# A graph network of four layers: count items of 4 destinations by 196 low parts in place of 8 by 392

## The chip, the cores and the metric

The kernel runs on one core of a Trainium2 chip. The time is device microseconds (us) of that core, from the profiler's or the runtime's clock; three runs of the kernel before gave 7007.84, 7017.1 and 7025.17 us, so the median is 7017.1 us. One more execution was profiled; it took 7010.0 us, and the rows below come from it.

## The reference

Four graph layers follow each other on 6250 nodes with 64 features and 200000 edges, which come sorted by destination. Each layer normalises `x`, takes `h = max(layernorm(x), 0)` and adds its result to `x`:

```python
x = x + L0(h, edges, edge_attr_16)   # attention over incoming edges: segment softmax, segment sum
x = x + L1(h, edges)                 # 4 steps: neigh = segment_sum(emb[dst], src); emb = relu(base + neigh @ W2.T)
x = x + L2(h, edge_attr_64, edges)   # relu of a product per edge, segment sum
x = x + L3(h, edges)                 # 2 hops: h = segment_sum(norm * h[src], dst); with self loops
```

L1 and L3 use the edges alone, without any value per edge. So both are products with one matrix that holds, for each destination and source, how many edges join them.

## The kernel before

Nodes are padded to NP = 6272 (49 tiles of 128), edges to 1568 chunks of 128. The program is a row of stages, each with its own buffers and semaphores, and each engine's instructions stand in the order in which they are written; no scheduler moves them.

**The count matrix.** `A` lies in HBM as `[NW * P, LO]` in bf16, which read as `[n, HI * LO]` is one row of 6272 counts for each destination. A source is split as `source = high * LO + low`, and with `WIN` destinations in a window the 128 rows of one tile are (destination in the window, high part). An *item* is one chunk of edges met with one window: `ohv` is a one-hot matrix of the row (128 edges by 128 rows), `ohl` one of the low part (128 edges by LO), and TensorE multiplies them into PSUM (`pc`, L578). A second product (L581) adds the tile of the item before it, `acc`, where both items have the same window. ScalarE copies the result to the next `acc` in a ring (`count`, L802). SyncE then takes each item in turn (L541 to L543): it loads one value of `flush` into a register, waits for the copy, and issues a store of `acc` to the rows of `A` that the value names; for an item that isn't the last of its window the value lies outside `A`, and the whole transfer is skipped by its bounds check. Each window is stored once.

**The items' place.** The items are cut in two halves (`CH = 2`, c = 0 and 1), worked side by side. They lie inside the loop of the attention layer (`edge_loop`, stage `att`). A turn of this loop has 8 tiles t of 7 chunks of edges, 28 turns in all. In the first 7 tiles of a turn (`t < CB`) each tile has CJ items of each half, interleaved over m with the matmuls that expand the rows of `xe` (L597). VectorE makes `S` (L665), then the one-hots of the tile (`items`, L674 and L677), then the scores (L685 to L692). GpSimd gathers rows of `tab_l` by one indirect DMA per chunk (L562), 1568 of them. ScalarE also issues the loads of each tile (L751, L752, L759) and copies sums out (L792). `count` waits for the store that used its slot of the ring a tile earlier (`s_st`).

**Ahead of it** the stage `items` (`item_columns`, L1387 on) works out which chunk and window each item has, gathers their destinations and sources in IT tiles of 128 items, and makes the columns `vals`, `lo` and `flush`. **Behind it** layer 1 reads `A` by columns (L1539, L1608), and layer 2 reads it by rows and transposes it for layer 3 (L933).

Sizes before: WIN 8, HI 16, LO 392, NW 784, items 2351 (2352 with one of padding), IT 19, CI 1176 items in a half, CJ 6.

Of the kernel before, what the change touches and what calls it, by code (L numbers as in the profile page):

```python
# [9 lines left out]
ALU = mybir.AluOpType  # L10
# [15 lines left out]

WIN = 8
HI = P // WIN  # L30
LO = NP // HI
NW = NP // WIN
ITEMS = NCH + NW - 1
IT = (ITEMS + P - 1) // P
CH = 2
CI = 1176
CJ = 6
CB = 7
CR = 6
NI = CH * CI  # L40
BIG = 3.0e38
GB, GQ = 28, 7
# [404 lines left out]
def edge_loop(nc, g):  # L447
# [7 lines left out]
    with Stage(nc, "att") as st:  # L455
# [58 lines left out]
        pt = st.ps("pt", [P, 512])  # L514
# [19 lines left out]
        with st.block() as block:  # L534

            @block.sync
            def _(sp):
# [9 lines left out]
                for c in range(CH):  # L547
                    for b in range(CR):
                        sp.wait_ge(s_st[c][b], 16 * (CI // CR))

# [18 lines left out]
            @block.tensor  # L569
            def _(pe):  # L570
                def item(i, t, c, m):
                    n = i * (CB * CJ) + (t * CJ + m)
                    h = t % 2
                    if m == 0:
                        pe.wait_ge(s_oh[c], i * (2 * CB) + (2 * t + 2))
                    if not known(n, 2):
                        pe.wait_ge(s_acc[c], n + (-1))
                    nc.tensor.matmul(pc[c][m % 2][:, 0:LO], ohv[c][h][:, m, :, 0], ohl[c][h][:, m // 2, :, m % 2],  # L578
                                     start=True, stop=False)
                    wait_reuse(pe, s_acc[c], n)  # L580
                    nc.tensor.matmul(pc[c][m % 2][:, 0:LO], ohv[c][h][:, m, :, 1], acc[c][(m - 1) % CR][:, :],  # L581
                                     start=False, stop=True).then_inc(s_mm[c], 1)

                def attributes(i, t):
                    k = t % NQ
                    n = i * SL + t
                    if not known(n, 2):
                        pe.wait_ge(s_t1, n - 1)
                    pe.wait_ge(s_ea[k], i * (16 * R) + (16 * (t // NQ) + 16))
                    nc.tensor.matmul(pl[k % 2][:, 0:GQ * D], ea[k][:, :], we[:, :], start=True, stop=False,  # L590
                                     skip_group_check=True)
                    pe.wait_ge(s_S, n + 1)
                    pe.wait_ge(s_xe[k], i * (16 * R) + (16 * (t // NQ) + 16))

                def expand(t, j):
                    k = t % NQ
                    mm = nc.tensor.matmul(pl[k % 2][:, j * D:(j + 1) * D], S[t // NQ][:, k * GQ + j, :], xe[k][:, j, :],  # L597
                                          start=False, stop=j == GQ - 1, skip_group_check=True)
                    if j == GQ - 1:
                        mm.then_inc(s_pl, 1)  # L600

                def scores(b, s):
                    wait_reuse(pe, s_xb, b)
                    pe.wait_ge(s_L, b + 1)
                    nc.tensor.transpose(LT, L[s][:, :, :].rearrange("p h c -> p (h c)"), g.ident[:, :]).then_inc(s_LT, 1)

                def back(b):
                    pe.wait_ge(s_exp, b + 1)
                    nc.tensor.transpose(pt[:, P:P + GH], ex[:, :], g.ident[0:GH, 0:GH])
                    nc.tensor.transpose(pt[:, P + GH:P + 2 * GH], top_[:, :], g.ident[0:GH, 0:GH]).then_inc(s_back, 1)  # L610

                def sums(b, s, q, js):
                    n = b * NQ + q
                    if js[0] == 0:
                        wait_reuse(pe, s_ev, n)
                        pe.wait_ge(s_exm, b + 1)
                        pe.wait_ge(s_msg, n + 1)
                    for j in js:
                        mm = nc.tensor.matmul(pm[:, j * W0:(j + 1) * W0], S[s][:, q * GQ + j, :],  # L619
                                              msg[:, q * GQ + j, :], start=True, stop=True)  # L620
                    if js[-1] == GQ - 1:
                        mm.then_inc(s_sum, 1)

                def turn(i):
                    for t in range(SL):
                        s, k = divmod(t, NQ)
                        b = i * R + s
                        first, second = not known(b, 1), not known(b, 2)
                        if k == 1 and first:
                            scores(b - 1, 1 - s)  # L630
                        for m in range(CJ):
                            if t < CB:
                                for c in range(CH):
                                    item(i, t, c, m)
                            if m == 0:
                                attributes(i, t)
                            expand(t, m)
                            if m == CJ - 1:
                                expand(t, GQ - 1)
                            if k == 2 and m == 1 and first:  # L640
                                back(b - 1)
                            if k == 3 and first and m in (0, 1, 3, 4):
                                sums(b - 1, 1 - s, m // 3, range(0, 4) if m % 3 == 0 else range(4, GQ))
                            if k < 2 and second and m in (0, 1):
                                sums(b - 2, s, 2 + k, range(0, 4) if m == 0 else range(4, GQ))

                turns(pe, TURNS, turn)
                for q in (2, 3):
                    sums(LAST - 1, (LAST - 1) % R, q, range(GQ))
                scores(LAST, LAST % R)  # L650
                back(LAST)
                for q in range(NQ):
                    sums(LAST, LAST % R, q, range(GQ))
# [723 lines left out]
def item_columns(nc, g, st0):  # L1377
# [6 lines left out]
    with Stage(nc, "items") as st:  # L1384
        last_i = st.sb("last_i", [P, NCH], I32)
# [12 lines left out]
        lor = st.sb("lor", [P, IT, P])  # L1398
        cur, near = (st.sb(k, [P, IT * P]) for k in ("cur", "near"))
        end = st.sb("end", [1, 2])  # L1400
        pt = [st.ps(f"pt{k}", [P, 4, P]) for k in range(2)]
        s_l, s_d, s_io, s_t, s_tc, s_w, s_b, s_e = (st.sem(k) for k in
                                                    ("l", "d", "io", "t", "tc", "w", "b", "e"))
# [2 lines left out]
        with st.block() as block:  # L1406
# [19 lines left out]
            @block.vector  # L1426
            def _(dve):
                v = nc.vector
                step = InOrder(dve, s_d)
                dve.wait_ge(s_l, 16)  # L1430
                dve.wait_ge(s_io, 2)

                step(v.tensor_scalar(last_i[:, :], last_i[:, :], 3, None, ALU.logical_shift_right))
                step(v.tensor_tensor(key[:, :], last_i[:, :], ci[:, :], ALU.add))
                step(v.tensor_copy(item[:, :], icol[:, :]))
                for t in range(IT):
                    step(v.tensor_scalar(junk[:, :], key[:, :], item[:, t:t + 1], 0.0, ALU.is_lt, ALU.add,
                                         accum_out=chunk[:, t:t + 1]))
                step(v.tensor_copy(chunk_i[:, :], chunk[:, :]))
                step(v.tensor_tensor(win[:, :], item[:, :], chunk[:, :], ALU.subtract))  # L1440
                step(v.memset(end[:, 0:1], -1.0))
                step(v.memset(end[:, 1:2], OUTSIDE))
                dve.sem_inc(s_go, 1)
        with st.block() as block:
# [16 lines left out]
            def _(dve):  # L1461
                v = nc.vector
                step = InOrder(dve, s_d, IT + 7)
# [12 lines left out]
                for k, to in enumerate((g.vals[:, :, 0], g.lo[:, :])):  # L1476
                    for n, r in enumerate(range(0, IT, 4)):
                        m = min(4 * P, NI - r * P)
                        dve.wait_ge(s_t, k * 5 + n + 1)
                        v.tensor_copy(to[:, r * P:r * P + m],  # L1480
                                      pt[(k * 5 + n) % 2][:, :, :].rearrange("p k e -> p (k e)")[:, 0:m]).then_inc(s_tc, 1)
                dve.wait_ge(s_b, 32)
                step(v.tensor_tensor(near[:, :], cur[:, :], near[:, :], ALU.is_equal))
                for c in range(1, CH):
# [13 lines left out]
            @block.tensor  # L1498
            def _(pe):
                for k, a in enumerate((rkr, lor)):  # L1500
                    pe.wait_ge(s_d, IT + 7 + 8)
                    for n, r in enumerate(range(0, IT, 4)):
                        if k * 5 + n >= 2:
                            pe.wait_ge(s_tc, k * 5 + n - 1)
                        for q in range(min(4, IT - r)):
                            mm = nc.tensor.transpose(pt[(k * 5 + n) % 2][:, q, :], a[:, r + q, :], g.ident[:, :])
                        mm.then_inc(s_t, 1)


# [546 lines left out]
```

## Time and profile before

| what | value |
|---|---|
| median of three runs | 7017.1 us |
| profiled execution, its own time | 7010.0 us |
| its span, first to last instruction | 7008.2 us |
| stage `items` and the constants behind it | about 556 to 706 us of the span |
| stage `att`, first gather to last store of the join | 709.2 to 3169.5 us |
| GpSimd busy in the whole span | 3937.1 us |
| granted clock of TensorE, mean | 0.738 |

The busy time of an engine doesn't count instructions of its queue. SyncE computes nothing, so it has no line of busy time; its loads of registers and its issues of DMAs are seen in the views of the queue alone, where it is called SP.

### The profile page before, as it was taken

The page shows a single profiled execution, that of the slowest core. Times are in us where ns is not written, and L with a number is a line of the kernel's source. Part 1 is how long each engine was busy: PE and PEld are TensorE (multiplying, and loading weights), DVE is VectorE, ACT ScalarE, POOL GpSimd, SP SyncE. Part 2 cuts the span into 40 slices and gives each one's busy share as a digit, 9 for nine tenths or more (in the row PEclk, how much of TensorE's full clock was granted, in tenths as well). Part 3 has the DMA queues.
Part 4 walks back from the last instruction along what each step waited for, and adds up shares of the span by engine and source line. Part 5 has one row for each costly group of instructions (what it writes and reads, how often), then busy time and mean ns, then how long its engine had stood idle before and what let it go on. Part 6 is the DMA issues. An engine that isn't in the chain of part 4 may idle for free. (4 is left out here: it accounts for less than half of the span.)

```text
span 7008.2 us, 115532 instructions
## 1 busy us (share of the span) xinstructions
PE 4953.6 (71%) x35142; PEld 4206.3 (60%) x35142; DVE 3131.2 (45%) x3916; ACT 1792.0 (26%) x3844; POOL 3937.1 (56%) x3496
## 2 busy tenths in 40 slices
PE   0041788888888888871299977777787777861698
PEld 0040455555555555550299977777777777760698
DVE  2585777777777777761722121111111111112422
ACT  0000455555555555540000002222222222220000
POOL 0273787888888888875000007777777777765000
PEclk9955888888888888885599985555555555555898
DMA  7011455555555555541299956666666666651796
GB/s 316 19 33 46 141 150 152 148 148 150 147 148 149 148 150 152 148 134 38 89 369 362 368 178 195 204 200 199 197 204 201 204 200 199 200 171 25 290 386 233
DMA packets 661030, 1260.27 MB, mean 180 GB/s; under 512 B 173453, under 2 KB 467662, under 8 KB 635160
## 3 DMA queue, kind: packets, MB, share of 16 engines
q1 hardware_dynamic: 382552, 725.95, 30.0%
q10 hardware_dynamic: 166656, 412.78, 17.0%
q0 software_dynamic: 111424, 117.64, 8.1%
q14 instruction: 319, 2.61, 0.1%
q8 instruction: 79, 1.29, 0.1%
HBM read 926.24 MB, written 487.07 MB: 202 GB/s over the span
## 5 line engine op out<-in xcount | busy, mean ns | idle before, releaser
L562 POOL DMA_INDIRECT att_gl<-tab_l,att_ix x1568 | 1947.8, 1242 | 487.6 <-issue 461.2
L1035 POOL DMA_INDIRECT sum_gl<-tab_l,sum_ixs x1568 | 1552.8, 990 | 561.2 <-issue 502.4
L802 ACT ACTIVATE att_acc<-att_pc 128x392 bf16<-128x392 f32 x2352 | 1086.2, 496 | 1399.3 <-PE att_pc L581 1251.1
L578 PE MATMUL att_pc<-att_ohl,att_ohv 128*128 128x392 bf16 x2352 | 856.8, 364 | 274.9 <-DVE att_ohl L677 274.6
L989 PE MATMUL sum_pm<-sum_msg,sum_S 128*128 128x64 f32 x3136 | 680.6, 409 | 443.9 <-ACT sum_msg L1012 443.6
L581 PE MATMUL att_pc<-att_acc,att_ohv 128*128 128x392 bf16 x2352 | 848.6, 361 | 162.2 <-ACT att_acc L802 158.3
L989 PEld LDWEIGHTS sum_pm<-sum_msg,sum_S 128*128 128x128 f32 x3136 | 652.9, 318 | 478.6 <-issue 478.5
L959 DVE TENSOR_TENSOR sum_t<-sum_pb,sum_gl 128x512 f32<-128x512 f32 x196 | 135.5, 691 | 1664.0 <-DMA sum_gl<-tab_l,sum_ixs 1457.7
L971 PE MATMUL sum_pb<-sum_wbs,sum_ea 64*128 64x64 f32 x3136 | 694.5, 419 | 25.6 <-DMA sum_ea<-in_ea64T 25.6
L971 PEld LDWEIGHTS sum_pb<-sum_wbs,sum_ea 64*128 64x128 f32 x3136 | 676.1, 329 | 37.2 <-DMA sum_ea<-in_ea64T 25.8
L597 PEld LDWEIGHTS att_pl<-att_xe,att_S 128*128 128x128 f32 x3136 | 577.1, 207 | 157.4 <-issue 134.6
L1646 PE MATMUL l_pn<-l_E,l_a 128*128 128x192 bf16 x7203 | 603.9, 247 | 12.0 <-DVE l_E L1517 12.0
L1646 PEld LDWEIGHTS l_pn<-l_E,l_a 128*128 128x128 bf16 x7203 | 596.3, 98 | 14.0 <-issue 12.2
L578 PEld LDWEIGHTS att_pc<-att_ohl,att_ohv 128*128 128x128 bf16 x2352 | 306.2, 130 | 400.4 <-DVE att_ohl L677 294.7
L581 PEld LDWEIGHTS att_pc<-att_acc,att_ohv 128*128 128x128 bf16 x2352 | 243.8, 104 | 493.6 <-ACT att_acc L802 435.4
L677 DVE TENSOR_TENSOR att_ohl<-att_c_lo,cnt_lo 128x2352 bf16<-128x2352 f16 x392 | 538.6, 1374 | 0.0
L597 PE MATMUL att_pl<-att_xe,att_S 128*128 128x64 f32 x3136 | 526.3, 264 | 0.0
L619 PE MATMUL att_pm<-att_msg,att_S 128*128 128x69 f32 x3136 | 512.5, 313 | 13.0 <-ACT att_o L792 11.1
L219 POOL MEMSET tab_hT<- 1x6272 f32 x2 | 10.6, 5318 | 892.7 <-POOLq L209 892.7
L1002 ACT ACTIVATE sum_at<-sum_pt 128x512 bf16<-128x512 f32 (+1 forms) x637 | 306.7, 594 | 737.2 <-PE sum_pt L981 737.2
L619 PEld LDWEIGHTS att_pm<-att_msg,att_S 128*128 128x128 f32 x3136 | 470.4, 228 | 20.4 <-issue 15.5
L1881 PE MATMUL l_pn<-l_E,l_at 128*128 128x192 bf16 x4802 | 404.7, 248 | 58.0 <-DVE l_E L1517 58.0
(310 smaller groups left out, 5355.1 us busy)
## 6 DMA issues: line engine op xcount, KB each, us to landing
A<-att_acc SPq DMA_DIRECT2D x2352, 98.0 KB
l_a<-A SPq DMA_DIRECT2D x147, 1568.0 KB, 8.8
l_at<-AT SPq DMA_DIRECT2D x98, 1568.0 KB, 8.4
att_dall<-in_dst ACTq DMA_DIRECT2D x224, 448.0 KB
sum_dall<-in_dst SPq DMA_DIRECT2D x196, 512.0 KB, 4.8
sum_a<-A SPq DMA_DIRECT2D x49, 1568.0 KB
AT<-sum_at ACTq DMA_DIRECT2D x49, 1568.0 KB, 6.8
tot<-att_o ACTq DMA_DIRECT2D x56, 1022.0 KB
```

The lines of the kernel that those rows point to most:

```text
L562: nc.gpsimd.indirect_dma_start(out=gl[s][:, c, :], out_offset=None, in_=g.tab_l, in_offset=bass.IndirectOffsetOnAxis(ap=ix[s][:, c:c + 1], ...
L578: nc.tensor.matmul(pc[c][m % 2][:, 0:LO], ohv[c][h][:, m, :, 0], ohl[c][h][:, m // 2, :, m % 2], start=True, stop=False)
L581: nc.tensor.matmul(pc[c][m % 2][:, 0:LO], ohv[c][h][:, m, :, 1], acc[c][(m - 1) % CR][:, :], start=False, stop=True).then_inc(s_mm[c], 1)
L597: mm = nc.tensor.matmul(pl[k % 2][:, j * D:(j + 1) * D], S[t // NQ][:, k * GQ + j, :], xe[k][:, j, :], start=False, stop=j == GQ - 1, skip ...
L619: mm = nc.tensor.matmul(pm[:, j * W0:(j + 1) * W0], S[s][:, q * GQ + j, :], msg[:, q * GQ + j, :], start=True, stop=True)
L677: v.tensor_tensor(ohl[c][h][:, :, :, :], spread(c_lo2[:, :, :].unsqueeze(1), [P, CJ // 2, LO, 2]), spread(g.lo[:, bass.ds(n0, CJ)].rearran ...
L802: nc.scalar.activation(acc[c][m][:, :], pc[c][m % 2][:, 0:LO], ACT.Copy).then_inc(s_acc[c], 1)
L971: mm = nc.tensor.matmul(pb[s][:, j, :], ea[s][:, j * P:(j + 1) * P], wbs[:, :], start=True, stop=True)
L989: mm = nc.tensor.matmul(pm[s][:, j, :], S[s][:, j, :], msg[s][:, j, :], start=True, stop=True)
L1035: nc.gpsimd.indirect_dma_start(out=gl[s][:, j, :], out_offset=None, in_=g.tab_l, in_offset=bass.IndirectOffsetOnAxis(ap=ixs[s][:, j:j + 1] ...
L1646: mm = nc.tensor.matmul(pn[k][q // 2][:, q % 2 * 3 * D:(q % 2 + 1) * 3 * D], a[c][:, t, q * P:(q + 1) * P], E3[p % 2][:, c * PIECE + t, :] ...
L1881: mm = nc.tensor.matmul(pn[s][:, 0:3 * D], at[s][:, q * P:(q + 1) * P], E3[hop][:, q, :], start=(q == 0), stop=(q == NT - 1))
```

## The change

WIN goes from 8 to 4. From it follow HI 32, LO 196, NW 1568, 3135 items (3136 with one of padding), and IT 25. CI becomes 1568, CJ 8, and the ring CR 8. An item's one-hot of the row keeps 128 columns, that of the low part has 196. The matrix `A` has the same bytes in the same order, since `NW * LO` is the same. In a tile with items there are now 8 pairs of items; the seven matmuls of L597 stand behind the first seven.

```diff
-WIN = 8
+WIN = 4
 HI = P // WIN
 LO = NP // HI
 NW = NP // WIN
 ITEMS = NCH + NW - 1
 IT = (ITEMS + P - 1) // P
 CH = 2
-CI = 1176
-CJ = 6
+CI = 1568
+CJ = 8
 CB = 7
-CR = 6
+CR = 8
 NI = CH * CI
@@ edge_loop, tensor @@
                             if m == 0:
                                 attributes(i, t)
-                            expand(t, m)
-                            if m == CJ - 1:
-                                expand(t, GQ - 1)
+                            if m < GQ:
+                                expand(t, m)
@@ item_columns @@
+        NB = len(range(0, IT, 4))
...
-                step(v.tensor_scalar(last_i[:, :], last_i[:, :], 3, None, ALU.logical_shift_right))
+                step(v.tensor_scalar(last_i[:, :], last_i[:, :], 2, None, ALU.logical_shift_right))
...
-                        dve.wait_ge(s_t, k * 5 + n + 1)
+                        dve.wait_ge(s_t, k * NB + n + 1)
```

The other edits of `item_columns` put NB for the number 5 in the same way.

On SyncE, stage `att`: the queue where the first tile's items of the first turn end and the second tile's begin. `cnt_flush` is the list of rows, `acc0` and `acc1` are the rings of the two halves with the slot behind them. Before:

```order
L541 TENSOR_LOAD cnt_flush
L543 ISA [waits att_acc0]
L543 DMA A<-att_acc0_5 128x392
L541 TENSOR_LOAD cnt_flush
L543 ISA [waits att_acc1]
L543 DMA A<-att_acc1_5 128x392
L541 TENSOR_LOAD cnt_flush
L543 ISA [waits att_acc0]
L543 DMA A<-att_acc0_0 128x392
```

Now, at the end of the first tile:

```order
L541 TENSOR_LOAD cnt_flush
L543 ISA [waits att_acc0]
L543 DMA A<-att_acc0_7 128x196
L541 TENSOR_LOAD cnt_flush
L543 ISA [waits att_acc1]
L543 DMA A<-att_acc1_7 128x196
L541 TENSOR_LOAD cnt_flush
L543 ISA [waits att_acc0]
L543 DMA A<-att_acc0_0 128x196
```

The three steps of one item are the same, with half the columns; the slot starts again after 16 items instead of 12, and the rows of slots 6 and 7 are new.

On TensorE, the same place, the last pair of items of a tile and the first of the next. Before:

```order
L578 MATMUL att_pc0_1<-att_ohl0_0,att_ohv0_0 128x392 [waits att_acc0]
L581 MATMUL att_pc0_1<-att_acc0_4,att_ohv0_0 128x392 [waits att_acc0]
L578 MATMUL att_pc1_1<-att_ohl1_0,att_ohv1_0 128x392 [waits att_acc1]
L581 MATMUL att_pc1_1<-att_acc1_4,att_ohv1_0 128x392 [waits att_acc1]
L597 MATMUL att_pl0<-att_xe0,att_S0 128x64 x2
L578 MATMUL att_pc0_0<-att_ohl0_1,att_ohv0_1 128x392 [waits att_acc0,att_oh0]
```

Now:

```order
L597 MATMUL att_pl0<-att_xe0,att_S0 128x64
L578 MATMUL att_pc0_1<-att_ohl0_0,att_ohv0_0 128x196 [waits att_acc0]
L581 MATMUL att_pc0_1<-att_acc0_6,att_ohv0_0 128x196 [waits att_acc0]
L578 MATMUL att_pc1_1<-att_ohl1_0,att_ohv1_0 128x196 [waits att_acc1]
L581 MATMUL att_pc1_1<-att_acc1_6,att_ohv1_0 128x196 [waits att_acc1]
L578 MATMUL att_pc0_0<-att_ohl0_1,att_ohv0_1 128x196 [waits att_acc0,att_oh0]
```

Each product has half the columns, a tile has 32 of them instead of 24, and the last expanding matmul of a tile now stands ahead of the last pair of items.

## Rows read from the trace of the kernel before

**Rows 1.** The page: the span.
```profile
span 7008.2 us, 115532 instructions
```

**Rows 2.** Groups by form, 700 to 3600 us: busy, mean ns | idle before, releaser.
```profile
L562 POOL DMA_INDIRECT att_gl<-tab_l,att_ix x1568 | 1947.8, 1242 | 487.6 <-issue 461.2 <-DMA att_ix<-in_src_cols 13.6 <-DVE att_msg L714 12.8
L802 ACT ACTIVATE att_acc<-att_pc 128x392 bf16<-128x392 f32 x2352 | 1086.2, 496 | 1399.3 <-PE att_pc L581 1251.1 <-issue 109.2 <-ACT att_o L792 18.1
L581 PE MATMUL att_pc<-att_acc,att_ohv 128*128 128x392 bf16 x2352 | 848.6, 361 | 162.2 <-ACT att_acc L802 158.3 <-issue 0.7
L677 DVE TENSOR_TENSOR att_ohl<-att_c_lo,cnt_lo 128x2352 bf16<-128x2352 f16 x392 | 538.6, 1374 | 0.0
L674 DVE TENSOR_TENSOR att_ohv<-att_c_row,cnt_vals 128x1536 bf16<-128x1536 f16 x392 | 373.2, 952 | 0.0
L792 ACT ACTIVATE att_o<-att_pm 128x483 f32<-128x483 f32 x224 | 128.4, 573 | 150.5 <-PE att_pm L619 148.3 <-issue 2.2
```

**Rows 3.** Tile `att_gl`: gathers (min/median/max ns, first and last start), then who waited for it.
```profile
L562 POOL DMA_INDIRECT att_gl<-tab_l,att_ix x1568: 940/947/6252, 709.2 to 3133.8; - x196
  DVE att_t L685: 59.6, 18
```

**Rows 4.** Waits of the SP queue, 720 to 3130 us: total, times, longest.
```profile
SPq L543 <- ACT att_acc L802: 433.5, 271, 10.5
```

**Rows 5.** Timeline of SP: start, length, and how many issues merged; four windows.
```profile
718.54 2408.95 SPq L543 DMA_DIRECT2D A<-att_acc  x2352
2114.23 5.34 SPq L543 DMA_DIRECT2D A<-att_acc  x8
2116.95 0.34 SPq L543 DMA_DIRECT2D A<-att_acc  x1
2116.95 0.98 SPq L543 DMA_DIRECT2D A<-att_acc  x2
```

**Rows 6.** Lines L541 and L543 on SP: ns min/median/max, first and last start.
```profile
L541 SPq TENSOR_LOAD <-cnt_flush x2352: 260/269/986, 706.7 to 3126.7; - x196
L543 SPq DMA_DIRECT2D A<-att_acc x2352: 73/78/361, 718.5 to 3127.2; - x196
```

**Rows 7.** DMA in 717 to 3140 us: queue, packets, MB, share of 16 engines.
```profile
q10 hardware_dynamic: 116982, 226.54, 29.6%
q0 software_dynamic: 50027, 51.33, 11.3%
q1 hardware_dynamic: 112896, 78.73, 10.2%
```

**Rows 8.** Timeline of ACT between the items of two turns.
```profile
2001.89 0.94 ACT L802 ACTIVATE att_acc<-att_pc 128x392 bf16<-128x392 f32 x2
2012.50 0.50 ACT L802 ACTIVATE att_acc<-att_pc 128x392 bf16<-128x392 f32 x1 [3.75 <-issue]
```

**Rows 9.** Timeline of SP, end of the stage, and landing of the join's load.
```profile
3126.35 1.15 SPq L543 DMA_DIRECT2D A<-att_acc  x2
3166.92 0.38 SPq L853 DMA_DIRECT2D att_old<-A  x1
DMA to landing us min/median/max: 1.7/1.7/1.7
```

**Rows 10.** Timeline of the stage `items`.
```profile
563.24 1.85 DVE L1437 TENSOR_SCALAR_CACHE_REDUCE items_junk<-items_key,items_item 128x1568 f32<-128x1568 f32 x1
600.08 0.99 POOL L1420 DMA_INDIRECT items_dr<-in_dst_rows,items_chunk_i  x1 [42.36 <-DVEq L1443]
646.34 0.94 POOL L1422 DMA_INDIRECT items_sr<-in_src_rows,items_chunk_i  x1 [0.30 <-issue]
652.90 1.43 DVE L1465 CAST items_lor<-items_sr 128x2432 f32<-128x2432 int32 x1 [53.15 <-PEq L1406]
668.40 4.85 PE L1506 MATMUL items_pt<-top_ident,items_rkr 128*128 128x128 f32 x19 [121.83 <-DVE items_rkr L1475]
696.05 1.37 DVE L1496 TENSOR_SCALAR cnt_flush<-items_cur 1x2352 int32<-1x2352 f32 x1
```

More of the change, by code:

```diff
@@ L1478, in _ @@
                         m = min(4 * P, NI - r * P)
-                        dve.wait_ge(s_t, k * 5 + n + 1)
+                        dve.wait_ge(s_t, k * NB + n + 1)
                         v.tensor_copy(to[:, r * P:r * P + m],
-                                      pt[(k * 5 + n) % 2][:, :, :].rearrange("p k e -> p (k e)")[:, 0:m]).then_inc(s_tc, 1)
+                                      pt[(k * NB + n) % 2][:, :, :].rearrange("p k e -> p (k e)")[:, 0:m]).then_inc(s_tc, 1)
                 dve.wait_ge(s_b, 32)
@@ L1502, in _ @@
                     for n, r in enumerate(range(0, IT, 4)):
-                        if k * 5 + n >= 2:
-                            pe.wait_ge(s_tc, k * 5 + n - 1)
+                        if k * NB + n >= 2:
+                            pe.wait_ge(s_tc, k * NB + n - 1)
                         for q in range(min(4, IT - r)):
-                            mm = nc.tensor.transpose(pt[(k * 5 + n) % 2][:, q, :], a[:, r + q, :], g.ident[:, :])
+                            mm = nc.tensor.transpose(pt[(k * NB + n) % 2][:, q, :], a[:, r + q, :], g.ident[:, :])
                         mm.then_inc(s_t, 1)
```

## The prediction, on record before the result

> **What bounds the kernel now.** I read the page first (span 7008.2 us [rows 1]; the execution itself took 7010.0 us), then the groups of the stage `att`, since the change's loop lies there [rows 2]. GpSimd's 1568 gathers fill it: 1242 ns each on average, 947 at the median [rows 3], and an idle time of 487.6 us before them that is nearly all "issue", 0.3 us each. 1568 × 1.242 + 487.6 = 2435 us, and the gathers run from 709.2 to 3133.8 us [rows 3], so GpSimd hardly ever waits: it is the engine that sets this stage. Two others are not far behind. VectorE waited only 59.6 us for gathers in 18 waits [rows 3], so the loop of VectorE, TensorE and ScalarE is some 2% shorter than GpSimd's. The third is on no page of busy time: SyncE, which takes every item, stored or not. Its queue runs from 718.54 us for 2408.95 us over 2352 items [rows 5], and in that time it waited 433.5 us for ScalarE [rows 4]. The other 1975 us it worked: 82% of the stage, on items whose number now grows by a third. That is where I look.
>
> **SyncE's price of an item.** For each item SP loads a register from `flush`, 269 ns at the median [rows 6], waits for the copy, sets the address and issues the transfer. An issue that the bounds check skips takes 73 to 78 ns, one that stores takes 340 (0.34) [rows 5, 6]; the difference is 0.265 us. Stores can be counted: queue q1 moved 112896 packets [rows 7], which is 784 × (128 rows + 16 for the semaphore), one store for each of the NW windows. So:
> - stores: 784 × 0.265 = 208 us; what is left, 1975 − 208 = 1767 us, over 2352 items is 0.751 us an item.
> - now: 3136 × 0.751 = 2356 us, and 1568 windows × 0.265 = 416 us, together 2772 us.
> - the lower bound: a stretch without a wait has 8 issues in 5.34 us [rows 5], the last of them long. 5.34 − 0.34 = 5.00 us for seven steps, one with a store's 0.265, leaves 0.676 us a step. 3136 × 0.676 + 416 = 2536 us.
>
> I take 2745, near the upper one, since the average holds everything that the stage does to SP (slow register loads, up to 986 ns [rows 6], and the turn of the loop); a little of it goes by the 28 turns and by ScalarE's own DMAs, whose number stays. Both bounds are above GpSimd's 2435 us: SP becomes the bound. SP has 2745 / 28 = 98 us of work in a turn where the others need 87.
>
> **Whether SP is kept fed.** The ring holds 16 items (12 before), and a slot comes free when its store has landed. When ScalarE makes a turn's last copy, SP is that far behind less the landing; nearest row for it 1.7 us (a load, [rows 9]), I take 2 to 3. That leaves 13 items, 13 × 0.875 = 11.4 us. ScalarE's last and first copies of two turns lie 2002.83 to 2012.50 us apart, 9.7 us [rows 8]: no items stand in the eighth tile, and VectorE makes new one-hots only after it. So SP just gets over the gap; with a landing of 5 us it would starve about 1 us a turn. I add 15 us (0 to 30). SP's span: 2760 against 2409, **+351 us**.
>
> **The end of the stage.** Before, SP's last issue was at 3127.5 and the join's load at 3166.9 us [rows 9]; the 39 us are the eighth tile and the last block behind ScalarE's last copy. That copy will be some 10 us further ahead of SP's last store, so **−10 us** (0 to −13).
>
> **What gets cheaper lies beside.** TensorE: half the columns, a third more products. ScalarE: 496 ns for 392 columns, 573 for 483 [rows 2], so 0.85 ns a column and about 330 ns for 196; 3136 × 0.33 = 1035 us of busy time against 1086. What limits a half is a chain: L581, copy, next L581. L581 takes 361 ns [rows 2] and loses about 80, an estimate from 196 columns at the full level of the clock (2.4 GHz); I put 0.1 us for the two semaphores. That is 0.36 + 0.50 + 0.10 = 0.96 us a pair before and 0.28 + 0.33 + 0.10 = 0.71 now. Six times 0.96 is 5.8 us a tile, eight times 0.71 is 5.7. The chain gains nothing, though the engines have more room in it. VectorE: 1536 elements take 952 ns and 2352 take 1374 [rows 2], 0.517 ns an element; `ohv` grows to 1217, `ohl` falls to 969 ns, and the two together from 2326 to 2186 ns, −55 us over 392. The gathers exceed 947 ns because VectorE's instructions hold them up; that excess, 295 × 1568 = 463 us, falls with the pair to some 435, −28 us. All of this is hidden behind SP. The halved store is still 128 rows, so I leave its issue at 0.34 us.
>
> **The stage `items`.** IT goes from 19 to 25, and this stage is one serial path [rows 10].
> - L1437: 600.08 − 563.24 = 36.8 us for 19 tiles, 1.94 each, six more: +11.6.
> - 12 more gathers: (646.34 − 600.08) / 37 = 1.25 us each: +15.0.
> - from 652.90 to 697.4 us everything goes by 2432 elements, now 3200: 44.5 × 0.316 = +14.1 at most, since fixed parts stay (+9 at least).
>
> **+41 us**, with 36 as the lower bound. Behind `att` nothing moves: `A` has the same bytes in the same order, and the joined row is half as wide.
>
> **Sum.** 351 − 10 + 41 = +382 us on 7010.0: 7392 us. The median of the runs stands 7 us above the profiled execution, so I forecast **7398 us**, +5.4%. The lower bound of an item alone gives 2536 − 2409 − 10 + 36 = +153 us, 7163; the upper 2772 + 30 − 2409 + 41 = +434 us, 7444.
>
> **Rivals.**
> - *SP's clean pace* (a price in between). The average before has short stalls in it; SP fed without a pause might go at 0.70 us: 3136 × 0.70 + 416 = 2611, +202 − 10 + 41 = +233, 7243 us. For it: seven steps at 0.676. Against: they are one stretch, the average is of 2352.
> - *The stores come to bind too.* The 200704 rows of 392 bytes: q1 had 10.2% of 16 engines' time for 112896 packets over 2423 us [rows 7], 35 ns a packet. At the same price q1 takes 20%, at twice the price 41%, beside the 41% of q10 and q0 [rows 7]. Slots then free late; if landing goes from 2.5 to 6 us, SP starves 3 us in each turn, +80 us: 7475 us.
> - *GpSimd stays the bound* (the other side: not slower). The mechanism is that SP's 1975 us hide waits under the profile's grain, so that its true work is under 0.63 us an item: 3136 × 0.63 + 416 = 2392, the point from which GpSimd's 2435 − 28 = 2407 decides. Then the stage loses 28 us, `items` costs 41, and the time is 7017 + 13 = 7030 us, no change. Against it: no row shows 0.63, and the stretch of eight shows 0.676 in a queue that is never idle.
> - *TensorE, ScalarE and VectorE fall behind.* If the chain's latency doesn't shrink with the columns, eight pairs at 0.96 cost 1.9 us a tile more, 196 × 1.9 = 370 us on a loop of about 2375: 2745. That is SP's own number, so it would tie with it and add some 30 us by both getting in each other's way: 7425 us.
>
> The Trainium skill ("DMA: Bandwidth & Descriptors", Specifications) says that below 512 bytes a DMA engine reads, modifies and writes. It speaks against this change, as its rows shrink from 784 to 392 bytes; by it the second rival's doubled price would be the case. No run yet shows a write of that size.
>
> **Chances.** SP's bound as I price it 0.64; its clean pace 0.14; late stores 0.10; the slow chain 0.06; GpSimd 0.06, of which 0.02 faster. A measurement of this kernel tells 0.3%, 21 us, from no change. Faster 0.02, same 0.04, slower 0.94. The range goes from between the clean pace and the forecast to the late stores: 7270 to 7490 us.
>
> **What would show it.** SP's waits in `att` near zero where they were 433.5 us; its 3136 items over some 2760 us; ScalarE's copies ended by waits for stores of `A` (there are none now); GpSimd with long waits for `msg`, and more time of gathers ready before VectorE needs them; an issue of 0.34 us for each store. L581's copy near 330 ns. I am wrong if SP still waits hundreds of us for ScalarE, or if GpSimd's gathers still stand end to end.

## The result, and the profile after

| | before | after |
|---|---|---|
| device us, median | 7013.9 (7005.8 to 7025.2) | 7364.4 (7352.7 to 7375.6) |
| ratio | | 1.0498 [1.0486, 1.0509] |
| span of the profiled execution | 7008.2 | 7364.7 |

The kernel is 5.0% slower. 7398 us was forecast, with a range of 7270 to 7490. The two spans differ by 356.5 us, and that is the number to be taken apart. First SyncE's queue: three windows of its timeline (start, length, issues merged), in the kernel after.

```profile
span 7364.7 us, 124856 instructions
758.32 2732.58 SPq L543 DMA_DIRECT2D A<-att_acc  x3136
3480.23 10.67 SPq L543 DMA_DIRECT2D A<-att_acc  x17
3532.38 0.38 SPq L852 DMA_DIRECT2D att_old<-A  x1
```

The first of these lines answers to the first of [rows 5]: 2733 us for 3136 items, where 2409 went by for 2352. The queue starts 758.3 − 718.5 = 39.8 us later, takes 323.6 us more, and between its last issue (3490.9) and the join's load (3532.4) lie 41.5 us where 39.4 lay. Behind the load nothing is dearer: 3832.3 us to the end of the span against 3841.3. So 356.5 = 39.8 + 323.6 + 2.1 − 9.0. Whether SyncE was waiting in that time is told by the waits, of the whole stretch from 720 to 3600 us (engine and line, what released it: us in all, times, longest):

```profile
SPq L543 <- ACT att_acc L801: 19.3, 8, 10.7
ACT att_acc L801 <- DMA A<-att_acc: 416.8, 353, 4.4
POOL att_gl L562 <- DVE att_msg L713: 368.2, 54, 11.8
```

SyncE's 433.5 us of waiting [rows 4] have become 19.3. The waits have gone to the others: ScalarE waits 416.8 us for slots of the ring, which it never did before, and GpSimd 368.2 us for VectorE to give back a buffer, where it waited 12.8 us. That is how a bound shows that has no busy time: its queue never waits, and the engines with busy time all do. The tile `att_gl` and the groups by form of the same stretch (busy us, mean ns, idle before), with two lines of SyncE's instructions (ns min/median/max):

```profile
L562 POOL DMA_INDIRECT att_gl<-tab_l,att_ix x1568: 938/947/1994, 749.4 to 3473.1; - x196
  DVE att_t L684: 4.3, 3
L562 POOL DMA_INDIRECT att_gl<-tab_l,att_ix x1568 | 1886.5, 1203 | 848.3 <-issue 467.7 <-DVE att_msg L713 368.2 <-DMA att_ix<-in_src_cols 12.4
L801 ACT ACTIVATE att_acc<-att_pc 128x196 bf16<-128x196 f32 x3136 | 968.5, 332 | 1822.7 <-PE att_pc L581 1187.5 <-DMA A<-att_acc 416.8 <-issue 135.5
L581 PE MATMUL att_pc<-att_acc,att_ohv 128*128 128x196 bf16 x3136 | 932.5, 312 | 367.4 <-ACT att_acc L801 350.0 <-issue 1.7
L673 DVE TENSOR_TENSOR att_ohv<-att_c_row,cnt_vals 128x2048 bf16<-128x2048 f16 x392 | 477.1, 1217 | 0.0
L676 DVE TENSOR_TENSOR att_ohl<-att_c_lo,cnt_lo 128x1568 bf16<-128x1568 f16 x392 | 378.9, 966 | 0.0
L541 SPq TENSOR_LOAD <-cnt_flush x3136: 261/268/980, 746.9 to 3490.1; - x196
L543 SPq DMA_DIRECT2D A<-att_acc x3136: 73/222/1475, 758.3 to 3490.6; - x196
```

VectorE now waits 4.3 us for gathers in place of 59.6 [rows 3]: they lie ready. A copy takes 332 ns. A skipped issue still takes 73 ns, and one that stores 0.34 us (the one at 3487.31 us, for one); half of the 3136 issues store. In the middle of the stage the windows (stretch, its length, busy us of PE, PEld, DVE, ACT, POOL with instructions, granted clock, DMA share, GB/s) say one thing more. The kernel before:

```profile
1500.00:2000.00 500.00, 417.33 (x2393) 284.94 (x2392) 380.36 (x497) 260.87 (x589) 401.23 (x325) 0.87 0.52 151
```

The kernel after:

```profile
1500.00:2000.00 500.00, 414.94 (x2380) 325.39 (x2380) 324.50 (x434) 204.91 (x650) 335.98 (x282) 0.69 0.51 132
```

The granted clock fell from 0.87 to 0.69, between the levels of 1.2 and 2.4 GHz. So the shorter products take 312 ns at the mean and not the 280 that I had put. Is that a part of the 356 us, or does it lie beside SyncE? The experiments had to tell.

### The profile page after: what moved, and what is told of

It is laid out like the page before. It is cut to its first block and busy times, and to the rows that moved or that the text cites. A ratio compares the mean times of both kernels' runs of the same rounds, so it can differ in the third digit from the quotient of the medians.

```text
span 7364.7 us, 124856 instructions
## 1 busy us (share of the span) xinstructions
PE 5224.4 (71%) x36722; PEld 4626.7 (63%) x36722; DVE 3102.4 (42%) x3932; ACT 1677.6 (23%) x4628; POOL 3886.4 (53%) x3508
## 3 DMA queue, kind: packets, MB, share of 16 engines
q10 hardware_dynamic: 166656, 412.78, 16.6%
## 5 line engine op out<-in xcount | busy, mean ns | idle before, releaser
L562 POOL DMA_INDIRECT att_gl<-tab_l,att_ix x1568 | 1886.5, 1203 | 848.3 <-issue 467.7
L801 ACT ACTIVATE att_acc<-att_pc 128x196 bf16<-128x196 f32 x3136 | 968.5, 332 | 1822.7 <-PE att_pc L581 1187.5
L581 PE MATMUL att_pc<-att_acc,att_ohv 128*128 128x196 bf16 x3136 | 932.5, 312 | 367.4 <-ACT att_acc L801 350.0
L578 PE MATMUL att_pc<-att_ohl,att_ohv 128*128 128x196 bf16 x3136 | 936.5, 313 | 139.7 <-DVE att_ohl L676 138.6
L597 PEld LDWEIGHTS att_pl<-att_xe,att_S 128*128 128x128 f32 x3136 | 701.5, 269 | 150.6 <-issue 142.4
L581 PEld LDWEIGHTS att_pc<-att_acc,att_ohv 128*128 128x128 bf16 x3136 | 366.3, 117 | 658.1 <-ACT att_acc L801 578.0
L597 PE MATMUL att_pl<-att_xe,att_S 128*128 128x64 f32 x3136 | 732.7, 331 | 0.0
L619 PE MATMUL att_pm<-att_msg,att_S 128*128 128x69 f32 x3136 | 617.4, 357 | 9.7 <-ACT att_o L791 6.3
L578 PEld LDWEIGHTS att_pc<-att_ohl,att_ohv 128*128 128x128 bf16 x3136 | 488.1, 156 | 185.4 <-DVE att_ohl L676 147.1
L619 PEld LDWEIGHTS att_pm<-att_msg,att_S 128*128 128x128 f32 x3136 | 574.4, 271 | 13.5 <-issue 8.9
L673 DVE TENSOR_TENSOR att_ohv<-att_c_row,cnt_vals 128x2048 bf16<-128x2048 f16 x392 | 477.1, 1217 | 0.0
```

Of the source, the lines that this page charges most:

```text
L562: nc.gpsimd.indirect_dma_start(out=gl[s][:, c, :], out_offset=None, in_=g.tab_l, in_offset=bass.IndirectOffsetOnAxis(ap=ix[s][:, c:c + 1], ...
L673: v.tensor_tensor(ohv[c][h][:, :, :, :], spread(c_row2[:, :, :].unsqueeze(1), [P, CJ, P, 2]), spread(g.vals[:, bass.ds(n0, CJ), :].unsquee ...
L801: nc.scalar.activation(acc[c][m][:, :], pc[c][m % 2][:, 0:LO], ACT.Copy).then_inc(s_acc[c], 1)
```

## The experiments

Every ratio is to the kernel before, run on the same chip with it. Differences between two experiments are taken from their ratios, as the chips differ by some 20 us; 0.01 is 70 us.

**1. Is it SyncE's queue, and at what price? Two loads of the register per item, in the kernel before.**

```diff
-row = sp.value_load(g.flush[...])
+at = g.flush[...]
+row = sp.value_load(at) + sp.value_load(at)      # flush holds half the value
```

> The kernel before, with a second register load of SyncE per item (the row is the sum of two loads of half its value). Theory S (SyncE's work per item is the price of the change): its work goes from 1975 us to 1975 + 2352 x 0.38 (0.31 for a load with its address, some 0.07 for the addition) = 2870 us, over GpSimd's 2435, so the kernel gets slower by 380 to 460 us, about 7430, though no tile, product or store has changed. Rival C (the chain of narrow products and copies is what the change cost): SyncE has room, 433 us of waits, and the time rises by less than 50 us. Rival L (late stores of 392-byte rows): stores are as before, no change.

Measured: 1.0533 [1.0515, 1.0550], 7410.9 us. SyncE's timeline, the waits, and the window in the middle of the stage:

```profile
728.61 2802.15 SPq L544 DMA_DIRECT2D A<-att_acc  x2352
SPq L544 <- ACT att_acc L803: 7.1, 6, 2.9
ACT att_acc L803 <- DMA A<-att_acc: 513.2, 355, 4.5
1500.00:2000.00 500.00, 392.27 (x2060) 263.45 (x2060) 330.19 (x426) 222.56 (x498) 341.10 (x279) 0.81 0.47 128
```

No engine with a busy time got any more work, and yet this kernel is as slow as the changed one, with the same signs: SyncE never waits, ScalarE waits for slots. SyncE worked 2802 − 7 = 2795 us, 820 more than before; over 2352 that is 0.35 us for a load and an addition. The waits took 426 us of it, and the queue's span grew by the rest, 393; the ratio gives 374 us, just under the 380 to 460 expected. It is the changed kernel's mechanism without any of its change.

**2. The same from the other side: the changed kernel with one load for four items.**

```diff
+if m % 4 == 0:
+    rows = [four registers from g.flush[...], one load for each half c]
-row = sp.value_load(g.flush[...])
+row = rows[c][m % 4]
```

> The changed kernel, with one register load of SyncE for four items of a half in place of one each. Theory S: if a load of four values costs near the 268 ns of one, an item's work falls by 0.75 x 0.35 = 0.26 us, 3136 x 0.26 = 820 us off 2732, below GpSimd's some 2400; the stage is GpSimd's again and the time 7364 - 330 = 7035 (7015 to 7070). If the chip charges every register of a load in full, only about 0.04 us an item goes: 7240 or more. Rivals C and L: the chain and the stores stay as they are, so 7364 within 20 us.

Measured: 1.0126 [1.0109, 1.0142], 7122.2 us: 0.0372 or 261 us below the changed kernel. That lies between the two numbers that I had for it, above the 7035 of a stage that is GpSimd's again and below the 7240 of a load that is charged in full for each register; neither account foresaw it.

```profile
757.31 2479.77 SPq L553 DMA_DIRECT2D A<-att_acc  x3136
L451 SPq TENSOR_LOAD <-cnt_flush x784: 292/298/932, 745.7 to 3233.3; - x196
SPq L553 <- ACT att_acc L811: 652.7, 586, 10.5
POOL att_gl L572 <- DVE att_msg L723: 120.8, 51, 5.6
L572 POOL DMA_INDIRECT att_gl<-tab_l,att_ix x1568 | 1899.5, 1211 | 598.1 <-issue 463.9 <-DVE att_msg L723 120.8 <-DMA att_ix<-in_src_cols 13.4
1500.00:2000.00 500.00, 434.51 (x2640) 341.06 (x2638) 354.20 (x475) 224.94 (x712) 370.21 (x312) 0.74 0.62 144
```

SyncE now waits 652.7 us: it sets nothing any more. But GpSimd doesn't set the stage either, for it still waits 120.8 us for VectorE. A second bound stood behind SyncE: the loop of VectorE, TensorE and ScalarE, which takes 2480 us where GpSimd's own work and idle time without VectorE come to 1899.5 + 598.1 − 120.8 = 2377. In TensorE's timeline it is seen why (start, length; L588 and L591 are L578 and L581 of the changed kernel):

```profile
2012.36 0.37 PE L588 MATMUL att_pc<-att_ohl,att_ohv 128*128 128x196 bf16 x1
2012.53 0.37 PE L591 MATMUL att_pc<-att_acc,att_ohv 128*128 128x196 bf16 x1
2012.69 0.37 PE L588 MATMUL att_pc<-att_ohl,att_ohv 128*128 128x196 bf16 x1
2012.85 0.37 PE L591 MATMUL att_pc<-att_acc,att_ohv 128*128 128x196 bf16 x1
2013.01 0.58 PE L607 MATMUL att_pl<-att_xe,att_S 128*128 128x64 f32 x2
2013.39 0.37 PE L588 MATMUL att_pc<-att_ohl,att_ohv 128*128 128x196 bf16 x1
2014.41 0.37 PE L588 MATMUL att_pc<-att_ohl,att_ohv 128*128 128x196 bf16 x1
2015.08 0.25 PE L588 MATMUL att_pc<-att_ohl,att_ohv 128*128 128x196 bf16 x1
```

The first step of m is shown whole, with the four products of its two halves c and the two expanding ones (L607 is L597 of the changed kernel); of the next three steps only the first product of half 0. A step takes 1.03 us, then 1.02, and from 2014.41 on, where the clock goes up (0.37 us a product becomes 0.25), 0.67. In the slow steps the products start every 0.16 us, one right behind the other, and the two expanding ones take up the rest: there TensorE's own work fills the step, and not the chain of product and copy. Halving the columns did shorten the chain, as forecast, to 0.7 us, but that counts only where the clock is granted.

**3. Is it the clock? The second experiment's kernel with the first product of every item issued twice.** The second one starts PSUM anew, so that the values stay the same and 3136 products are work for nothing.

```diff
+nc.tensor.matmul(pc[c][m % 2][:, 0:LO], ohv..., ohl..., start=True, stop=True)
 nc.tensor.matmul(pc[c][m % 2][:, 0:LO], ohv..., ohl..., start=True, stop=False)
```

> The changed kernel with one load for four items (e3) and, in addition, the first product of every item (L578) made twice over the same PSUM tile; the second replaces the first. In e3 the loop of VectorE, TensorE and ScalarE took 89.3 us a turn against 86.4 before, at a granted clock of 0.76 against 0.87. Theory K (the narrow products leave TensorE idle often enough that the clock falls, and the slow clock lengthens the chain): the added columns raise the clock to 0.82 or more, the loop gets shorter, and the time falls by 20 to 60 us below e3's 7122. Rival W (the loop is longer because a tile has eight pairs with fixed costs each, and the clock only follows): 3136 more products on TensorE make it 20 to 150 us slower, whatever the clock does.

Measured: 1.0021 [1.0006, 1.0036], 7028.5 us. It does more and is 0.0105 below the second experiment, 74 us faster.

```profile
756.77 2401.23 SPq L553 DMA_DIRECT2D A<-att_acc  x3136
L572 POOL DMA_INDIRECT att_gl<-tab_l,att_ix x1568 | 1925.5, 1228 | 488.4 <-issue 458.0 <-DMA att_ix<-in_src_cols 17.6 <-DVE att_msg L725 12.8
1500.00:2000.00 500.00, 419.89 (x3385) 349.48 (x3384) 377.06 (x505) 236.12 (x743) 400.28 (x328) 0.89 0.60 152
2016.16 0.25 PE L588 MATMUL att_pc<-att_ohl,att_ohv 128*128 128x196 bf16 x1
2016.88 0.25 PE L588 MATMUL att_pc<-att_ohl,att_ohv 128*128 128x196 bf16 x1
```

The clock is 0.89 in the middle of the stage in place of 0.74, the step of m shown takes 0.72 us with six products of the two halves in it, and GpSimd's idle time is "issue" again: its gathers stand end to end, as they did before the change. The stage takes 1925.5 + 488.4 = 2414 us by them, 21 less than the 2435 of [rows 2]. This kernel holds the whole change, and with both bounds lifted it stands where GpSimd puts it: 15 us above the kernel before by the ratio, some 25 less than the 40 us that `items` adds. The Trainium skill ("TensorE: Matmul & The Clock Gate", Why this matters for your kernels) names padding as one means against a clock that goes down and up again in products of few rows. No product is padded here, but 3136 that add columns for nothing took the granted clock from 0.74 to 0.89.

**4. The control: the same doubled product in the kernel before,** where the clock was at 0.87 already.

> The kernel before with L578 made twice in the same way, 2352 more products of 392 columns: a control of e7. TensorE gets 0.17 us more a product, some 2 us a tile with items in which it was 83% busy. Theory K and W alike: the clock stays near 0.87 or rises a little, the loop gets longer than GpSimd's 2435 us, 60 to 250 us slower.

Measured: 1.0123 [1.0091, 1.0155], 7101.1 us.

```profile
1500.00:2000.00 500.00, 449.80 (x2781) 316.76 (x2780) 372.85 (x485) 255.56 (x556) 388.95 (x312) 0.92 0.51 145
```

From 0.87 to 0.92 there was little to gain, and 2352 more products of 392 columns cost 86 us. So the doubled product has no gain of its own; the third experiment's came with the clock.

**5. Does the kernel before gain from a cheaper SyncE? One load for two items in it.** Edit as in the second experiment, with 2 in place of 4.

> The kernel before, with one register load of SyncE for two items of a half. Theory S with GpSimd as the bound of the kernel before: SyncE's work falls by some 2352 x 0.17 = 400 us, but it was not the bound; within 20 us of the kernel before. Rival: if SyncE already set the pace of the kernel before in part, it gets faster by more than 30 us.

Measured: 0.9990 [0.9980, 1.0000], no change.

```profile
719.07 2408.19 SPq L553 DMA_DIRECT2D A<-att_acc  x2352
```

Its queue takes 2408 us as before and only waits more, 597 us against 433.5. So its work fell by some 164 us, not by the 400 expected: one load of two values is hardly cheaper than two loads of one. SyncE was in truth not the bound before; its 433.5 us were slack, and the change used them up. A load of two values took 479 ns at the median, more than a load of four (298) or of one (269).

**6. How far behind GpSimd was VectorE's loop? The kernel before with each one-hot instruction cut in three.** Shorter instructions of VectorE hold a gather up for less time.

```diff
-v.tensor_tensor(ohv[c][h][:, :, :, :], ...)      # 1536 elements; ohl 2352
+for q in range(3):
+    v.tensor_tensor(ohv[c][h][:, 2*q:2*q+2, :, :], ...)     # 512; ohl 784
```

> The kernel before, with each one-hot instruction of VectorE (ohv 952 ns, ohl 1374 ns) cut into three of two items. The claim tested is that GpSimd sets the stage in the kernel before and that its gathers are held up by VectorE's instruction in flight: shorter ones hold it up less. The excess of 463 us over 947 ns a gather should fall to some 250 to 300, but VectorE's own loop was only about 2% shorter than GpSimd's and gets some 0.6 us a tile more of fixed cost, so the gain is bounded: 10 to 60 us faster. Rival: the excess is not VectorE's doing, gathers stay at 1242 ns and the time rises by the fixed cost, 0 to 100 us slower.

Measured: 1.0076 [1.0053, 1.0100], 7097.9 us: slower, and I had expected faster.

```profile
L565 POOL DMA_INDIRECT att_gl<-tab_l,att_ix x1568 | 1748.6, 1115 | 753.4 <-issue 473.0 <-DVE att_msg L722 269.0 <-DMA att_ix<-in_src_cols 11.3
```

The mechanism is right: a gather falls from 1242 to 1115 ns, 199 us in all. The Trainium skill ("SBUF — State Buffer", SBUF: two separate sides) says that a VectorE instruction with two inputs in SBUF takes the ports that it shares with GpSimd for its whole length if it starts first, against a GpSimd instruction that reads SBUF. The one-hots have two inputs in SBUF and a gather reads its indices there, and the row agrees, since of GpSimd's work nothing was changed; which part of a gather is held up no row shows. But the freed time went into 269 us of waiting for VectorE, whose two one-hots had grown by 108 us through the fixed part of four more instructions in a tile and half. GpSimd and VectorE's loop are bounds within 2% of each other; who relieves the one pays at the other.

**7 to 10. Is there a version that beats both?** Four kernels took the reliefs together. In the seventh the kernel before with one load for two items has ScalarE's loads of `ea` and `xe` issued by SyncE; the eighth adds the cut in three.

> The kernel before with one load of SyncE for two items, and with the loads of ea and xe (L751, L752) issued by SyncE instead of ScalarE. ScalarE gets some 0.9 us a tile free, so the loop of VectorE, TensorE and ScalarE should be shorter by 1 to 5 us a turn. If GpSimd's gathers set the stage of the kernel before, the time stays within 25 us of it, and VectorE waits for gathers more than the 60 us of before. If that loop sets it, the time falls by 30 to 130 us.

> e11 with the one-hot instructions of VectorE cut in three as in e6, where the gathers' mean fell from 1242 to 1115 ns and the loop of the others became the bound at some 2490 us. If both bounds of the kernel before are as I hold, lowering them together must gain where each alone didn't: gathers 1568 x 1.42 = 2230 us, the loop 2490 less 1 to 5 us in each of 28 turns, so 0 to 80 us faster than the kernel before. Rival: ScalarE's issues are not in the chain; then it comes out like e6, some 60 us slower.

Measured: 1.0018 [1.0007, 1.0030] and 1.0021 [1.0009, 1.0034]. In the seventh the gathers stay end to end (1256 ns), so it could gain nothing. In the eighth they take 1134 ns and GpSimd waits 183.6 us for VectorE: against the sixth experiment the loads' move and the cheaper SyncE are worth some 38 of the 53 us that the cut had lost. Expected were 0 to 80 us less than before, and it is 15 us more. The ninth kernel is the changed one with one load for four items, the doubled product, SyncE's loads and a cut in two; the tenth is the ninth with the loads given back to ScalarE.

> The changed kernel with all that the runs so far point to: one load of SyncE for four items, the first product twice, the loads of ea and xe on SyncE, and each one-hot instruction of VectorE cut in two. In e7 GpSimd's gathers stood end to end again at 1228 ns. If both bounds have to come down together, the gathers fall to some 1130 ns (2260 us for the stage against 2414) and the loop of the others, shortened by ScalarE's room and lengthened by 0.3 us a tile of fixed cost, comes to 2330 to 2420: 0 to 70 us faster than e7's 7029, so between 30 us faster and the same as the kernel before. If the loop can't go below 86 us a turn, it equals e7.

> e14 without the move of the loads to SyncE. The gathers' mean falls as in e14, and the loop of the others keeps ScalarE's issues: 10 to 60 us slower than e14 if they are in the chain, the same if they aren't.

Measured: 1.0131 [1.0110, 1.0152] and 1.0084 [1.0067, 1.0101]. Gathers in the tenth, as groups by form have them, in the slowest of its four executions (7125.7 us):

```profile
L575 POOL DMA_INDIRECT att_gl<-tab_l,att_ix x1568 | 1697.2, 1082 | 766.7 <-issue 470.2 <-DVE att_msg L733 284.1 <-DMA att_ix<-in_src_cols 12.4
```

GpSimd's work is 228 us less than in the third experiment, but it waits 284 us for VectorE, and both kernels are slower than the third's. The ninth misses what was expected of it, 30 us less than before up to no change, by some 90 us; and the tenth, expected to equal it or to be slower, is 33 us faster. Nothing that I tried beats the kernel before; why SyncE's loads help in the eighth and hurt in the ninth stays open.

## Why the prediction was right, and where it missed

**SyncE becomes the bound: right.** Its waits went from 433.5 to 19.3 us, experiment 1 makes the effect through SyncE alone, and experiment 2 takes 0.0372 of 0.0498 away through SyncE alone; the rest is the second bound and `items`.

**The price of an item: right within 2%.** Measured: (2732.6 − 19.3) / 3136 = 0.865 us with stores, and 0.733 without (1568 × 0.265 / 3136 = 0.1325 taken off). The upper bound used 0.751; the 2745 us that I took answer to 0.743, and 2713 were measured, which is −32 us. The average over the whole stage was the better guide than the one stretch at 0.676, and the rival with the clean pace of 0.70 (7243 us) falls.

**Starvation: the size right, by luck.** I put 15 us, for a little in every turn, and SyncE waited 19.3 us in 8 waits. But 16.6 us of them lie before 850 us, in the first turn and at its end, when SyncE had not yet fallen behind. From there to the end of the stage it waited 2.7 us: the ring carried it over every gap.

**The end of the stage, −10 us: the step that failed.** It was +2.1. I had argued that ScalarE's last copy would lie some 10 us ahead of SyncE. The last of ScalarE's copies in the timeline:

```profile
3488.25 0.56 ACT L801 ACTIVATE att_acc<-att_pc 128x196 bf16<-128x196 f32 x2 [0.64 <-PE att_pc L581]
```

SyncE's last issue began at 3490.6, only 2 us behind; in the turns before the distance was 11 to 12 us. SyncE caught up in the last turn, whose 112 issues took 83.4 us, while those of the turn before took 94.9. The reason stands in the kernel and in two more lines of SyncE's queue:

```profile
L541 SPq FUSED_REGOPS  x2886: 37/51/56, 841.6 to 3406.0; - x193
L542 SPq ALU_OP  x1456: 32/36/52, 840.0 to 3405.6; - x182
```

The first and the last turn are written out (`turns`: `turn(0)`, a loop, `turn(n - 1)`), so that the place in `flush` is a number there. In the 26 turns between, SyncE works it out in registers before almost every load, and these instructions end at 3406 us, where the last turn begins. In the last turn it goes from a skipped issue to the next in some 0.55 us, in the turns between in 0.65 or 0.71. That gives the 11 us, read from the trace and not isolated by a run. It also shows that SyncE's price is no constant: at 0.55 us an item it would have been under the 0.63 of the rival in which GpSimd stays the bound. A lead and a price that are read in a turn of the loop don't hold in a turn that is written out.

**The stage `items`, +41 us: right.** The gathers of `att` start 40.2 us later (749.4 against 709.2). The parts, from lines L1437, L1420 and L1465 as they start, and `flush`:

```profile
564.15 1.84 DVE L1437 TENSOR_SCALAR_CACHE_REDUCE items_junk<-items_key,items_item 128x1568 f32<-128x1568 f32 x1
612.34 0.99 POOL L1420 DMA_INDIRECT items_dr<-in_dst_rows,items_chunk_i  x1 [53.55 <-DVEq L1443]
L1465 DVE CAST items_lor<-items_sr x1: 1826/1826/1826, 681.0 to 681.0; 128x3200 f32<-128x3200 int32 x1
L1496 DVE TENSOR_SCALAR cnt_flush<-items_cur x1: 1780/1780/1780, 735.7 to 735.7; 1x3136 int32<-1x3136 f32 x1
```

Against [rows 10]: 48.2 − 36.8 = +11.4 up to the first gather (+11.6 forecast), from there to the cast 68.7 for 52.8, +15.8 (+15.0 forecast for the gathers), and from the cast to the end of `flush` 737.5 − 681.0 = 56.5 for 44.5, +12.0 (9 to 14.1 forecast).

**The one-hots and the copy: right.** 1217 and 966 ns against 1217 and 969 forecast, 332 against 330. The excess of the gathers fell more than forecast, from 1242 to 1203 ns, 61 us; it lay beside SyncE, as did everything here.

**The chain gains nothing, and it is all hidden behind SP: hidden, yes; the price failed.** At the full clock the steps of m shown above are 0.67 and 0.72 us, and I had 0.71. But I worked it out at the full clock alone, with 0.28 us for a product where 0.312 was measured. An item has half the columns, and with SyncE as the bound the stage is longer, so TensorE gets less to do in a microsecond. The two can be told apart: the longer stage alone takes the granted clock from 0.87 to 0.81 (experiment 1), the halved products in a stage of nearly the old length to 0.74 (experiment 2), both together to 0.69. At the lower level a step takes 1.02 us. In the changed kernel that is hidden, with SyncE at 2733 us; once SyncE is relieved it costs 2480 − 2401 = 79 us (experiments 2 and 3). The rival in which this loop falls behind was thus real as a second bound but didn't set the time; its cause was the clock, and not a latency that stays the same.

**Late stores and rows under 512 bytes: not borne out.** Queue q1 from 750 to 3530 us (packets, MB, share of 16 engines):

```profile
q1 hardware_dynamic: 225792, 78.78, 11.4%
```

225792 = 1568 × 144 packets in 11.4% of 16 engines' 2780 us are 22 ns each; they were 35 ns [rows 7]. A row of half the size cost two thirds, not the same and not double; a byte became dearer by some 28%. The Trainium skill ("DMA: Bandwidth & Descriptors", Specifications) asks for 512 bytes for the full rate and says that below them a DMA engine reads, modifies and writes. The lost rate agrees; the doubled price that the second rival tied to it doesn't show in these 392-byte rows. ScalarE's 416.8 us of waiting for stores are no sign of it: the first experiment has 513.2 of them with rows of 784 bytes, and experiment 3 has the 392-byte rows and no such loss.

**GpSimd stays the bound: not so, but its sum was near.** It had +13 us against the kernel before, from 28 us less in the stage and 41 more in `items`. Experiment 3 makes that case true, with two additions that the rival didn't have (one load for four items, the doubled product), and measured +15 us by the ratio: 21 less in the stage and 40 more in `items`, with the small rest elsewhere.

Why the end of the program behind the join is 9 us shorter wasn't looked into.

## What to carry to other kernels

Work out the price per item of the queue that only issues (register load, wait, address, issue), and set the product beside the stage's length; no page of busy times shows it, and its waits are the only slack that there is. Where a change splits work into more and smaller items, the bound may be there even though every engine's busy time falls. When a bound is lifted, look at the granted clock in the new trace: an engine that was slowed for want of work can be the next bound.

## What the runs showed of the hardware

- A load of one value into a register of SyncE took 268 ns at the median, of two 479, of four 298. These loads read SBUF. The Trainium skill ("Runtime: NRT & Kernel Launch", Instruction fetch mechanics) puts some 200 ns on each register that such an instruction loads from HBM, in bulk too. The load of two, 240 ns a register, would be near it; that of four, 75 ns a register over 784 loads, isn't. Why a load of two takes longer than one of four stays open.
- 3136 products of no use made a kernel 74 us faster, with the granted clock going from 0.74 to 0.89.
- The page's line on HBM counts 78.7 MB less written with 392-byte rows of `A`, although q1 moved the same bytes, 78.78 MB against 78.73 [rows 7]. This counter and the queue's disagree, and I have no run that says why.

Before:

```profile
HBM read 926.24 MB, written 487.07 MB: 202 GB/s over the span
```

After:

```profile
HBM read 928.16 MB, written 408.35 MB: 181 GB/s over the span
```
